# Transformer with experts and attention over the batch: keys awaited in every fourth step, expert work started one batch row earlier

**Profiler page.** One profiled execution on the slowest core, in us unless ns is written; L12 is line 12 of the kernel. 1 busy time (PEld: TensorE's weight loads), 2 busy tenths in 40 slices (PEclk: granted clock), 3 DMA queues, 4 the chain that ended last, 5 costly groups with the idle time before them and its releaser, 6 DMA issues. The chain is left out here.

```text
span 2858.4 us, 41081 instructions
## 1 busy us (share of the span) xinstructions
PE 2352.3 (82%) x14101; PEld 1418.2 (50%) x14101; DVE 1702.4 (60%) x3205; ACT 1169.0 (41%) x2549; POOL 777.0 (27%) x1431
## 2 busy tenths in 40 slices
PE   3788899999999999998979798898888986455554
PEld 1233345454555544455656565666566754233333
DVE  3455555555555555411268666876677768788883
ACT  0244455555555555543424333443434343222222
POOL 3223333433334434322212222132213121110000
PEclk9788799999999999988989898989889997666666
DMA  5322322222232223000000000000000000000000
GB/s 138 72 60 50 68 65 56 65 52 69 46 76 46 61 61 76 2 16 30 30 30 16 19 4 34 33 17 19 5 34 1 34 5 4 0 4 4 4 4 8
DMA packets 87826, 101.41 MB, mean 35 GB/s; under 512 B 11065, under 2 KB 82369, under 8 KB 83521
## 3 DMA queue, kind: packets, MB, share of 16 engines
q1 hardware_dynamic: 80770, 94.42, 13.5%
q10 hardware_dynamic: 6848, 4.36, 0.6%
HBM read 68.35 MB, written 29.62 MB: 34 GB/s over the span
## 5 line engine op out<-in xcount | busy, mean ns | idle before, releaser
L774 DVE TENSOR_REDUCE maxima<-scores 128x2 f32<-128x1024 f32 (+3 forms) x512 | 421.9, 824 | 538.2 <-PE scores L645 533.1
L493 PEld LDWEIGHTS experts_bank<-w,hidden 128*128 128x128 f32 x4096 | 536.0, 197 | 153.6 <-issue 150.2
L493 PE MATMUL experts_bank<-w,hidden 128*128 128x128 f32 x4096 | 562.6, 282 | 0.0
L882 ACT ACTIVATE probs<-turned 128x512 f32<-128x512 f32 (+3 forms) x1024 | 393.2, 435 | 151.9 <-issue 98.4
L970 POOL TENSOR_SCALAR_AFFINE_SELECT probs<-probs 128x256 f32<-128x256 f32 x512 | 212.4, 415 | 657.0 <-ACT probs L882 656.7
L481 ACT ACTIVATE hidden<-rest_bank 128x512 f32<-128x512 f32 x308 | 183.2, 595 | 454.1 <-issue 270.4
L475 PE MATMUL rest_bank<-xe,w 128*128 128x512 f32 x616 | 346.3, 651 | 24.5 <-POOL xe L464 19.4
L1691 POOL TENSOR_SCALAR shift<-mv2b 128x4 f32<-128x4 f32 x48 | 39.4, 820 | 967.6 <-DVE mv2b L1427 967.6
L1438 DVE TENSOR_TENSOR prod<-q,kv 128x2048 f32<-128x2048 f32 x64 | 146.1, 2284 | 158.5 <-ACT kv L1595 156.9
L481 ACT ACTIVATE hidden<-hidden_bank 128x512 f32<-128x512 f32 x204 | 121.6, 596 | 288.3 <-issue 229.8
L663 PE MATMUL turned<-q_stack,k_stack 51*128 51x512 bf16 (+3 forms) x1024 | 196.0, 319 | 27.7 <-ACT probs L882 16.3
(11 more groups left out here) (237 smaller groups left out, 3324.5 us busy)
## 6 DMA issues: line engine op xcount, KB each, us to landing
mask_all<-mask_scratch SPq DMA_DIRECT2D x32, 1024.0 KB, 5.1
stack_q<-parts_q SPq DMA_DIRECT2D x96, 128.0 KB, 2.5
stack_k<-parts_k SPq DMA_DIRECT2D x96, 128.0 KB, 2.4
q_stack<-stack_q SPq DMA_DIRECT2D x32, 384.0 KB, 5.8
k_stack<-stack_k SPq DMA_DIRECT2D x32, 384.0 KB, 9.4
x<-in_L_attn_batch_dram SPq DMA_DIRECT2D x16, 256.0 KB, 5.4
w<-in_L_ffn_W_dram ACTq DMA_DIRECT2D x16, 256.0 KB, 3.0
out_dram<-x SPq DMA_DIRECT2D x16, 256.0 KB, 2.3
```

The source lines that it names most:

```text
L493: mm = pe.matmul(bank[:, n * P:(n + 1) * P], m.hidden[:, q % 4, n * P:(n + 1) * P], t.w2[:, k, :], start=False, stop=(k == E * F - 1), ski ...
L774: dve.tensor_reduce(mx[:, w % 2, :, p, qt], s_bank[:, :, 0:(qt + 1) * P], AX.X, ALU.max)\
L882: act.activation(probs[:, 2 * p + e, KEYS_AT[kt]:KEYS_AT[kt] + width], st_bank[:, e, 0:width], ACT.Exp, scale=SCALE).then_inc(s_exp, 1)
```

**Old kernel.**

| | before |
|---|---|
| median of 3 timed runs | 2865.48 us (2863.73 to 2867.63) |
| profiled execution | 2860.1 us, span 2858.4 us |
| mean granted TensorE clock | 0.885 of 2.4 GHz |
| TensorE busy | 2352.3 us (82%) |
| VectorE busy | 1702.4 us (60%) |
| ScalarE busy | 1169.0 us (41%) |
| GpSimd busy | 777.0 us (27%) |

**Reference program.**

```
x: (16, 512, 128)                        # 16 batch rows of 512 positions
x = x + ln(causal_attention(ln(x)))      # 16 heads of 8, along 512 positions
x = x + ln(experts(ln(x)))               # 8 experts 128 -> 512 -> 128, top-2 weights
x = x + ln(attention_over_batch(ln(x)))  # along the 16 batch rows, per position
x = x + ln(inner_ffn(ln(x)))             # 128 -> 64 -> 64*16 -> 64 -> 128
experts:   gate = x @ W_gate; weights = softmax of the two largest, zero elsewhere
           out = mean over e of weights[e] * (relu(x @ W1[e] + b1[e]) @ W2[e] + b2[e])
attention_over_batch: q, k, v = x @ Wq, x @ Wk, x @ Wv (+ biases); l = q.k * scale
           pos = reverse cumulative sum of sigmoid(l) over the keys
           l += value at pos on the line through points q.pos_emb (linear in between)
           out = softmax(l) @ v @ Wo + bo
```

**Change tried.** What it does:
- `FIRST_ITEM_STEP` is 32 steps (one batch row) lower, and 20 more items lie in the first half; the first opening step has none. Gates and their DMAs move to other batch rows. Groups 5 and 6 of the expert order are exchanged.
- Queries go into the bank of the weight sums, `w_bank`, one step ahead of their use, at TensorE's k = 19 and ScalarE's k = 20. `m2` then has three fills a step.
- VectorE's order: logits 0 first in steps with i not a multiple of 4 (`early`), then the keys' statistics (with a wait for the sum of their own group alone), then the sum's statistics, weight sums, product 0, the result's add of the step before, product 1, gate rows, product 2, the sum's add. The wait for keys is left in steps with i a multiple of 4. Where a step's sum is that of its own keys (`sum_is_for_keys`), the sum comes first as before.
- GpSimd takes the keys' root at k = 2 and the sum's at k = 5 (before, the other way round), ScalarE the sum's scale at k = 8 (before, 5), unless the sum is for the keys.

```diff
-ORDER = [(0, 1), (0, 2), (1, 1), (0, 3), (1, 2), (1, 3)] + [(c, r) for c in (2, 3) for r in range(1, R)]
+ORDER = [(0, 1), (1, 1), (0, 2), (0, 3), (1, 2), (1, 3)] + [(c, r) for c in (2, 3) for r in range(1, R)]
...
-EARLY_ITEMS = 4 * E * EARLY
+EARLY_ITEMS = 4 * E * EARLY + 20
...
-FIRST_ITEM_STEP = 32 * 3 + 24
-GATES_IN_ROW = {3: 0, 4: 1, 6: 2, 8: 3, 10: 4, 13: 5, 14: 6}
-HIGH_AFTER = {(3, 3): 0, (5, 3): 1, (7, 3): 2, (9, 3): 3, (11, 3): 4, (13, 3): 5, (15, 3): 6}
+FIRST_ITEM_STEP = 32 * 2 + 24
+GATES_IN_ROW = {2: 0, 3: 1, 5: 2, 7: 3, 9: 4, 11: 5, 13: 6}
+HIGH_AFTER = {(2, 3): 0, (4, 3): 1, (6, 3): 2, (8, 3): 3, (10, 3): 4, (12, 3): 5, (14, 3): 6}
...
         def pe_tail_items(pe, lo, hi):
...
-                if q > EARLY_ITEMS:
-                    m.pe_expert(pe, q - 1, y_bank)
+                m.pe_expert(pe, q - 1, y_bank)
...
+def group_of(keys):
+    return ROWS_FIRST + ORDER.index(divmod(keys, R))
...
+        self.queries = 0 if keys == 2 else attend + 1 if attend is not None and attend < GROUPS - 1 else None
+    def sum_is_for_keys(self):
+        return self.summed is not None and self.keys is not None and self.keys % R > 0 and group_of(self.keys) == self.summed
...
 def all_steps():
-    item = EARLY_ITEMS + 32
-    steps = [Step(EARLY_ITEMS + TAIL_ITEMS, 32 - TAIL_ITEMS, keys=0, gates=7), Step(item, 16, summed=6, keys=1, gates=8),
+    item = EARLY_ITEMS + TAIL_ITEMS
+    steps = [Step(item, 0, keys=0, gates=7), Step(item, 16, summed=6, keys=1, gates=8),
...
-    s_wsum = sem("weights_summed")
+    s_wsum, s_wsum_read = sem("weights_summed"), sem("weight_sums_read")
+    s_q, s_q_read = sem("queries_product"), sem("queries_copied")
...
         def before_m2(i):
-            return 0 if i == 0 else 4 * i - 3
+            return 3 * i - 4
...
         def pe_queries(pe, i):
-            pe.wait_ge(s_m2_read, before_m2(i) + 1)
+            if i > 1:
+                pe.wait_ge(s_wsum_read, i - 1)
...
-                mm = pe.matmul(m2[:, j * P:(j + 1) * P], kept[:, i % R, j * P:(j + 1) * P], t.w_at[:, 0:D], start=True, stop=True)
-            mm.then_inc(s_m2, 1)
+                mm = pe.matmul(w_bank[:, j * P:(j + 1) * P], kept[:, i % R, j * P:(j + 1) * P], t.w_at[:, 0:D], start=True, stop=True)
+            mm.then_inc(s_q, 1)
...
         def pe_weight_sums(pe, i):
...
+            pe.wait_ge(s_q_read, min(i + 1, GROUPS))
...
         def pe_step(pe, step):
...
+                if k == 19 and step.queries is not None:
+                    pe_queries(pe, step.queries)
...
-                    if k == 3:
-                        pe_queries(pe, i)
...
         def v_logits(dve, own, i, j):
...
-                dve.wait_ge(s_m2_read, before_m2(i) + 2)
+                dve.wait_ge(s_q_read, i + 1)
...
         def v_weight_sums(dve, own, i):
...
-            own(dve.reciprocal(wsum[:, :], w_bank[:, 0:G * H]))
-            dve.wait_ge(s_vec_q, own.value())
+            dve.reciprocal(wsum[:, :], w_bank[:, 0:G * H]).then_inc(s_wsum_read, 1)
+            dve.wait_ge(s_wsum_read, i)
...
         def v_step(dve, step):
...
-            n2 = before_m2(i) - (0 if attend else 1) if finish else None
-            if step.summed is not None:
+            n2 = before_m2(i) if finish else None
+            sum_first, early = step.sum_is_for_keys(), attend and finish and i % R > 0
+            if early:
+                v_logits(dve, own_m, i, 0)
+            if sum_first:
...
-            elif keys is not None:
+                m.v_sum_add(dve, step.summed)
+            if keys is not None:
+                if keys % R > 0:
+                    dve.wait_ge(m.s_x1, group_of(keys) + 1)
...
+            if step.summed is not None and not sum_first:
+                m.v_sum_stats(dve, step.summed)
...
-            if finish:
...
-            if finish:
+                if i > 1:
+                    v_last_add(dve, i - 1, before_m2(i - 1))
...
-            if step.summed is not None:
-                m.v_sum_add(dve, step.summed)
-                dve.wait_ge(m.s_x1, step.summed + 1)
-            if step.summed is not None and keys is not None:
-                v_keys_stats(dve, keys)
...
-            if keys is not None:
-                dve.wait_ge(s_m1_read, fill_of["high", keys] + 1)
+            if step.summed is not None and not sum_first:
+                m.v_sum_add(dve, step.summed)
+            if attend and i % R == 0:
+                dve.wait_ge(s_m1_read, fill_of["high", i + R - 1] + 1)
...
-            if attend:
+            if attend and not early:
...
-                v_last_add(dve, i, n2)
+                if not attend:
+                    v_last_add(dve, i, n2)
...
         def a_queries(act, i):
-            await_(act, passed["scalar"], s_m2, before_m2(i) + 1)
-            act.activation(q[:, :, :], m2[:, :].rearrange("p (g d) -> p g d", g=G), ACT.Copy).then_inc(s_m2_read, 1)
+            await_(act, passed["scalar"], s_q, i + 1)
+            act.activation(q[:, :, :], w_bank[:, :].rearrange("p (g d) -> p g d", g=G), ACT.Copy).then_inc(s_q_read, 1)
...
         def a_step(act, step, before):
...
-                if k == 5 and step.summed is not None:
+                if k == (5 if step.sum_is_for_keys() else 8) and step.summed is not None:
...
-                if k == 4 and attend:
-                    a_queries(act, i)
+                if k == 20 and step.queries is not None:
+                    a_queries(act, step.queries)
...
-                if item is not None and k == 0 and before is not None and before.items == 20:
+                if item is not None and k == 0 and before is not None and before.items == 0:
...
-                if item is not None and item % (E * F) == 28 and item < E * F * (GROUPS - 1) and step.items != 20:
+                if item is not None and item % (E * F) == 28 and item < E * F * (GROUPS - 1):
...
-                if k == 2 and step.summed is not None:
+                if k == (2 if step.sum_is_for_keys() else 5) and step.summed is not None:
...
-                if k == 5 and keys is not None:
+                if k == (5 if step.sum_is_for_keys() else 2) and keys is not None:
...
-                    await_(pool, passed["pool"], s_m2_read, before_m2(i) + 1)
+                    await_(pool, passed["pool"], s_m2_read, before_m2(i) + 2)
...
-                    await_(pool, passed["pool"], s_m2_read, before_m2(i) - (1 if step.attend is None else 0) + 3)
+                    await_(pool, passed["pool"], s_m2_read, before_m2(i) + 3)
...
-                        m.p_weighted_rows(pool, x)
-                        m.p_weighted_rows(pool, x + 1)
-                    if item == EARLY_ITEMS + TAIL_ITEMS:
...
```

More of the change, by code:

```diff
@@ L1374, in pe_step @@
             finish, last = step.finish is not None, step.attend is None
-            n2 = before_m2(i) - (1 if last else 0) if finish else None
+            n2 = before_m2(i) if finish else None
             for k in range(E * F + 2):
+                if k == 19 and step.queries is not None:
+                    pe_queries(pe, step.queries)
                 if step.attend is not None:
-                    if k == 3:
-                        pe_queries(pe, i)
                     if k in (4, 6, 9, 14):
```

**Forecast.** TensorE's round, not VectorE's gaps, was taken to bound steps with items. Gains of 63 + 22 + 24 - 4 = 105 us took the profiled 2860.1 to 2755, 2760 as timed median; own range 2738 to 2785, wider range 2715 to 2815.

**Outcome.** New time over old: 0.9694, so faster.

2776.8 us (median of 3 runs, 2775.2 to 2778.7) against 2865.5: a ratio of 0.9694, interval 0.9677 to 0.9710, 88.7 us less. Forecast were 2760 and 105 less.

A forecast was written before the change was run, and what follows sets the result against it.

The forecast's parts named there:

- Steps 1 to 9: Second half's steps 1 to 9: TensorE's waits and slow instructions go, 70 us less 7 for early logits, gain 63.
- keys' rows: TensorE's six waits for the keys' normalised rows in steps 1 to 9: all should go, 27.5 us.
- What they gain on TensorE is in the 63: Steps 4 and 8 keep the keys' wait and VectorE's 10.3 us expert-sum wait; their TensorE gain is counted in the 63.
- the mix 3 term: TensorE's nine waits at mix 3 in steps 1 to 9 go as the fourth product comes sooner, 16.2 us.
- The price of early logits: Logits 0 beside GpSimd's last root delays it: nothing to 3 us a step, taken as 1, 7 over seven steps.
- Steps 10 to 16: Gain 22 us, between 10 and 30: step 10 gives 7, step 11 10, steps 13 to 15 5, steps 12 and 16 nothing.
- Logits 0 saves 4.6, the add behind it costs 0.7, product 3 now waits 2.3: Steps 13 to 15, VectorE's order: a gain of 1.6 us each, 5 in all.
- a new wait at mix 0 drops TensorE's clock: Rival, weight sums to mix 2: at 1.2 GHz each step gives 22 us back, 2958 in all nine; chance 0.04.
- Opening: Three opening steps: item 224 starts 18 us earlier, one more keys' wait and slow instructions go; together 24, between 10 and 30.
- First half: Twenty more items there cost +4 us, between -4 and +20; at most 10 us longer in the profile.
- The full price of 35: First half: 20 moved items at 1.76 us each of TensorE would cost +35 us; rival with 2791, chance 0.07.
- above 89: Sign the forecast is wrong: steps of 24 items above 89 us, where steps 2, 3, 6 and 7 were put at 82 to 87.

The follow-up runs named there:

- e4: Changed kernel with logits 1 moved ahead of product 3, into VectorE's wait for mix 2, in all steps; 0.9749 of the kernel before.
- e5: Changed kernel with three of four output matmuls left out of every second second-half item but a group's last; 0.9613 of the kernel before.
- e9: Changed kernel with the turn of the normed rows and the products behind it one TensorE slot later, ahead of it one more item; 0.9698 of the kernel before.
- e3: Changed kernel with logits 0 of every step back in their old place, ahead of product 3; 0.9650 of the kernel before.
- e6: Changed kernel with matmuls nobody reads put into TensorE's idle time in the steps without items (11 to 16); 0.9594 of the kernel before.
- c2: Changed kernel with logits 0 early only in steps without items, a new group's rows early, and unread matmuls in steps without items; 2731.0 us, 0.9532 of the kernel before.
- e1: Kernel before with only the new group order, earlier experts' start, 20 more first-half items and an opening step without items; 0.9936 of the kernel before.
- e7: Changed kernel with the first two GpSimd products of a new group issued at the end of the step before; 0.9644 of the kernel before.
- e10: Changed kernel with a step's four kink products and their ScalarE copies moved from among the mixes to behind the projection; 0.9780 of the kernel before.

**Why the prediction came near, and what it missed.**

- *Steps 1 to 9: 63 forecast, 54 measured.* The waits named went as named: keys' rows 27.5 to nothing, mix 3 16.2 to 3.9, kinks 2.9 to nothing, slow mixes gone. Seven of the nine steps gave 45.4; what is missing is in steps 4 and 8, 3.4 and 5.2, where my terms make 9.0 each (4.6 for the rows, 1.8 at mix 3, 1.7 for the slow mix 1, 0.9 for the queries). The step that failed: "What they gain on TensorE is in the 63". I gave them the mix 3 term, but there logits 0 stays between mix 2 and product 3 (3.25 before and after, in the table), and TensorE waits 1.65 at mix 3 still. And TensorE, behind the 4.46 us for the new group's rows, stayed at 1.2 GHz longer: step 4's mix 0 began 18.9 us into it, at a granted clock of 0.51 up to there, before 16.3 us and 0.66. Why it stayed longer isn't shown. VectorE's wait for the expert sum, said to stay at 10.3 in each, grew to 14.5.
- *The reason was half right.* That VectorE's gap of 111.8 us would not come back as time held (62.4 of it moved to product 3, e4 moved it once more). That TensorE's round was the bound did not (e5, e9). The sum came near because the waits it counted lie on the loop ahead of mix 2 or the projection; the one it left out, for `o`, lies off it. By the reason given, a us of that wait would be worth as much as one of the others, and e9 shows that it is worth nothing; so that the sum came near is in part luck.
- *The price of early logits, 7 us over seven steps:* 9.0 by e3 in steps 3, 7, 8 and 9, nothing in the other five; 6.0 of it, in steps 3 and 7, stand at the relu that waits for the root. What I did not see is that with items they buy nothing.
- *Steps 10 to 16: 22 forecast, 11.5 measured.* Steps 10 and 11 gave 5.4 and 10.2 (7 and 10). Steps 13 to 15 gave nothing instead of 5, and 12 and 16 lost 3.9. In the term "Logits 0 saves 4.6, the add behind it costs 0.7, product 3 now waits 2.3" the clock is missing: before, the queries ran between weight sums and mix 0, and mix 0 took 1.94; now TensorE idles 2.59 there and mix 0 takes 3.65 (after, in the rows of e6 above). Before, in step 13:

```profile
2583.44 2.02 PE L1315 MATMUL rest_bank<-w_at,kept 128*128 128x128 f32 x8
2585.25 1.91 PE L1321 MATMUL rest_bank<-w_kink,kept 128*128 128x512 f32 x2
2587.97 1.94 PE L1337 MATMUL rest_bank<-ident,hidden 128*128 128x128 f32 x16 [0.81 <-DVE hidden L1504]
```

  It is the mechanism of the rival "a new wait at mix 0 drops TensorE's clock", which I gave 0.04 and looked for in the wrong steps. e6 returns 26 us, more than the term. (The stretch to mix 2 that this rival put at 22 us without waits takes 25.3 in c2's step 3, at a granted clock of 1.00.)
- *Opening: 24 forecast, 28.5 measured.* Item 224 started 31.2 us after the first half's end (50.2 before): 19.0 for a forecast 18; 7.2 came between it and step 1, where TensorE's waits for the normalised rows fell from 7.5 to 3.1, for 6; 2.3 came from the first half's shorter tail.
- *First half: +4 forecast, +12.6 in this pair of profiles,* which lies within the scatter: over all profiles +3.8, though the two with the old first half are 10.7 apart. e1 points the same way: 18 us less in the timed runs with 21.2 gained behind the last maximum leaves about +3. The full price of 35 is out.
- *Which checks failed:* steps 3 and 7 came to 90.3 and 89.8, above the 82 to 87 and just above 89; they end with the 4.46 us for the rows of a new group, which stood in the waits of before too (9.0 us, two times) and which I passed over. By the sign "above 89" steps 4 and 8 (94.9 and 93.5) count as wrong too. The first half was to be at most 10 us longer; in this pair of profiles it was 12.6. Steps 2 and 6 (85.2 and 85.0), the waits and the first item came as said.

**What to carry to other kernels.**

In these runs a wait was worth its length only on the loop that closes through the engines: cut a step where the work changes engines, and count what lies between the cuts; a wait that runs beside the other engine's stretch only moves (e9), unless it outlasts that stretch (e7). Before filling a gap, see whose queue the filler enters (ScalarE's in e10) or beside whom it runs (GpSimd, by e3), and in which steps the gap is already taken (e4). And what is taken out from between two dependent pieces of TensorE's work can leave it idle, and that can cost in clock what the removed work had cost (mix 0 in steps 13 to 15).

**What the runs showed of the hardware that was not expected.**

- 14 matmuls a step whose result nobody reads made the kernel some 26 us faster: the granted clock of steps 13 and 14 rose from 0.64 and 0.67 to 0.80, and the weight sums behind the idle time fell from 7.09 to 3.79 us.
- Behind 4.46 us of idle in a step full of items the weight sums took 6.93 us, nearly as long as behind 9.05 in a step without any (7.09).
- GpSimd's 128x4 operation took 2.07 us instead of 0.24 beside a VectorE product of two tensors; SBUF — State Buffer, "Who interferes with whom", in the Trainium skill says that these exclude each other, and here that agrees, at 1.8 us an instance: the operation ended 0.09 us behind the product. In most steps it was hidden; in steps 3 and 7 it reached TensorE.
